# Row loads ahead of weights and of a reload, and query transposes two tiles later, in a fused graph layer

**Trace summary.** The page is one execution under the profiler, slowest core; times in us unless marked ns, Lnnn a source line. Parts: engine busy times, 40 slices in busy tenths (PEclk is TensorE's granted clock), DMA queues, the critical chain, the costliest instruction groups (busy, mean ns, idle before and its releaser), DMA issues. The chain is left out here.

```text
span 1063.1 us, 11174 instructions
## 1 busy us (share of the span) xinstructions
PE 965.2 (91%) x4330; PEld 677.8 (64%) x4331; DVE 521.0 (49%) x822; ACT 210.6 (20%) x349; POOL 69.2 (7%) x111
## 2 busy tenths in 40 slices
PE   7998999998599999999999496999999995699995
PEld 6665667665365677787785253678787783555553
DVE  3778756633686863435313164256657525122322
ACT  4010222222252433133000002022032000113120
POOL 1100000000000000000001000000000000222321
PEclk9999999999799999999999788999999997599998
DMA  9954300003202323000006734372112012823330
GB/s 284 347 169 108 2 1 1 1 1 105 84 29 91 119 58 89 15 15 30 15 15 173 188 121 149 136 241 87 43 45 87 30 59 79 295 89 125 106 103 28
DMA packets 43095, 100.00 MB, mean 94 GB/s; under 512 B 8381, under 2 KB 19110, under 8 KB 42791
## 3 DMA queue, kind: packets, MB, share of 16 engines
q1 hardware_dynamic: 30974, 62.98, 19.7%
q0 software_dynamic: 6048, 20.79, 6.6%
q10 hardware_dynamic: 6024, 15.56, 4.3%
HBM read 76.24 MB, written 29.96 MB: 100 GB/s over the span
## 5 line engine op out<-in xcount | busy, mean ns | idle before, releaser
L144 PE MATMUL ps<-mem 128*125 128x384 f32 (+1 forms) x960 | 330.6, 498 | 31.2 <-DVE mem L1342 16.9
L144 PEld LDWEIGHTS ps<-mem 128*125 128x125 f32 x960 | 178.7, 191 | 154.7 <-issue 33.1
L956 PE MATMUL ps<-mem 125*128 125x250 f32 x1200 | 255.4, 374 | 2.7 <-DVE mem L901 1.6
L956 PEld LDWEIGHTS ps<-mem 125*128 125x128 f32 x1200 | 227.2, 189 | 31.8 <-issue 2.2
L974 PE MATMUL ps<-mem 128*125 128x384 f32 x480 | 157.3, 486 | 0.7 <-ACT mem L1155 0.7
L974 PEld LDWEIGHTS ps<-mem 128*125 128x125 f32 x480 | 88.7, 187 | 63.6 <-ACT mem L1155 1.0
L901 DVE SCALAR_TENSOR_TENSOR mem<-mem 125x2500 f32<-125x2500 f32 x10 | 27.6, 2762 | 100.4 <-PE ps L956 99.9
L881 ACT ACTIVATE mem<-mem,es 125x250 f32<-125x250 f32 x100 | 42.7, 493 | 141.8 <-DVE mem L1381 60.7
L1771 PE MATMUL ps<-mem 128*128 x156 | 53.8, 503 | 1.3 <-ACT mem L1624 0.7
L1752 PE MATMUL ps<-mem 128*128 x156 | 54.3, 505 | 0.6 <-issue 0.6
L457 DVE TENSOR_TENSOR mem<-mem 128x2560 f16<-128x2560 f16 (+1 forms) x50 | 50.9, 1078 | 0.0
(11 more groups left out here) (208 smaller groups left out, 809.1 us busy)
## 6 DMA issues: line engine op xcount, KB each, us to landing
mem<-L_ffn_W SPq DMA_DIRECT2D x8, 1152.0 KB, 12.1
x_d<-mem ACTq DMA_DIRECT2D x20, 375.0 KB
mem<-L_gnn_W SPq DMA_DIRECT2D x3, 2304.0 KB, 21.3
mT_d<-mem SPq DMA_DIRECT2D x10, 375.0 KB, 2.7
mem<-x SPq DMA_DIRECT2D x10, 375.0 KB
mem<-mT_d SPq DMA_DIRECT2D x10, 375.0 KB, 14.2
mem<-x_d POOLq DMA_DIRECT2D x5, 750.0 KB, 13.7
xa_d<-mem ACTq DMA_DIRECT2D x10, 375.0 KB
```

Of the source, the lines that this page charges most:

```text
L144: last = nc.tensor.matmul(ps[:R, bank + a, 0:HALF + a * more], lhs[:, k, :], w[:, k, a * HALF:(a + 1) * HALF + a * more], start=(k == 0), ...
L956: last = nc.tensor.matmul(ps[:, n, k % 2 * 2 * R:(k % 2 + 1) * 2 * R], x_all[:R, j, k * P:(k + 1) * P], att[:R, j, :], start=(j == 0), sto ...
```

**Old kernel.**

| what | before |
|---|---|
| median of 3 runs | 1067.82 us (1066.59 to 1069.85) |
| profiled execution, its span | 1064.83 us, 1063.1 us |
| TensorE busy | 965.2 us (91%) |
| VectorE busy, ScalarE busy | 521.0 us, 210.6 us |
| TensorE busy in 240 to 270 us, and in 270 to 285 us | 21.02 of 30 us, 8.62 of 15 us |
| granted TensorE clock in 270 to 285 us | 0.61 |
| TensorE busy in 580 to 600, 600 to 620, 640 to 660 us | 16.47, 6.67, 11.05 of 20 us each |
| granted TensorE clock in the same three | 0.98, 0.51, 0.76 |
| mixer weights Wo: issued; ks row: loaded to all partitions | 253.49 us; issued 268.89 us |

**Reference program.**

```python
def gat(x, W, a_src, a_dst, b):            # twice, relu between
    h = x @ W
    e = leaky_relu((h @ a_src)[src] + (h @ a_dst)[dst], 0.2)
    w = exp(e - segment_max(e, dst)[dst])
    return segment_sum(h[src] * (w / segment_sum(w, dst)[dst])[:, None], dst) + b

q, k, v = heads(xn @ Wq + bq), heads(xn @ Wk + bk), heads(xn @ Wv + bv)
qp = exp(q @ proj - max(q @ proj)); kp = exp(k @ proj - max(k @ proj))
ctx = (qp @ (kp.T @ v)) / (qp @ kp.sum(nodes) + 1e-6)
x = x + gat(relu(gat(xn, layer 1)), layer 2) + (ctx @ Wo + bo)
x = x + experts(layernorm(x))              # top-1 of 4
```

**Modification.** Four places are touched. In the key stage, the second half of the vector products with W2 is done together with the first, the window keys are computed behind the tile's other work, and the second half of the value projection follows the transposes of Wq. In the query stage, the load of Wo is issued after the loads of the rows (sums of keys, attention vectors); the transposes of tile t-2 stand inside the projection of tile t, behind its second and fourth quarter, where those of tile t-1 stood behind it; and VectorE's first `att_dve` stands at t=9 where it stood at t=8. In the mixer stage, GpSimd's reload of round one's output (`x2_back`) waits until the row of source scores has been loaded, the columns of round two are turned after mixer tile 3 where it was tile 4, and VectorE's adds are spread otherwise among the maxima.

```diff
@@ key stage, VectorE @@
                     if t == KEYS_AT:
-                        window_keys()
                         keep_keys()
...
-                        weights_by_vectors(W2_e, arow2, vcol, 0, vc2, (0,), range(K), ald2)
+                        weights_by_vectors(W2_e, arow2, vcol, 0, vc2, (0, 1), range(K), ald2)
...
-                    if t == 2:
-                        weights_by_vectors(W2_e, arow2, vcol, 0, vc2, (1,), range(K), ald2)
+                    if t == KEYS_AT - 1:
+                        window_keys()
@@ key stage, TensorE @@
-                    project_half(XT[t], Wv_s, 4, 1).then_inc(v_mm, 1)
                     if t >= FOLD_AT:
...
                         turn_rows(WqP, t - FOLD_AT, 2)
+                    project_half(XT[t], Wv_s, 4, 1).then_inc(v_mm, 1)
@@ constants @@
-        BEST_BY, TURN_AT, SCORE_AT = 4, 5, 7
+        BEST_BY, TURN_AT, SCORE_AT, ATT_AT = 4, 5, 7, 9
-        ES2_AFTER, TURN2_AFTER = 0, 4
+        ES2_AFTER, TURN2_AFTER = 0, 3
@@ SyncE @@
                 g1.load_row_s(sp)
-                sp.dma_start(Wo_s, Wo.rearrange("(k p) n -> p k n", p=P)).then_inc(wold, 16)
...
+                sp.dma_start(Wo_s, Wo.rearrange("(k p) n -> p k n", p=P)).then_inc(wold, 16)
                 sp.dma_start(b1_row, b1.partition_broadcast(P)).then_inc(b1ld, 16)
...
-                    if t == TURN_AT - 1:
+                    if t == TURN_AT - 2:
                         g1.store_columns(sp)
                         g1.load_rows(sp)
@@ GpSimd @@
                 pool.wait_ge(g1.y_mm, 3 * B)
+                pool.wait_ge(g2.row_s_ld, 16)
@@ query stage, ScalarE @@
                     extra(t, 0)
-                    for piece in pieces[2:8]:
+                    if t >= 2:
+                        keep_qT(t - 2, 0, 0)
+                    for piece in pieces[2:6]:
+                        penalty_piece(*piece)
+                    if t >= 2:
+                        keep_qT(t - 2, 1, 1)
+                    for piece in pieces[6:8]:
                         penalty_piece(*piece)
...
-                    if t <= HOOKED:
-                        for a in range(2):
-                            keep_qT(t - 1, a, a)
@@ mixer stage, ScalarE @@
-                    if t == TURN2_AFTER + 1:
+                    if t == TURN2_AFTER + 2:
                         g2.score_act(act, 0)
@@ query stage, VectorE @@
+                    if t == ATT_AT:
+                        dve.wait_ge(mT_st[1], 16 * MT_GROUP.count(1))
+                        g1.att_dve(dve, 0)
                     shift_q(t)
...
-                    if t == SCORE_AT + 1:
-                        dve.wait_ge(mT_st[1], 16 * MT_GROUP.count(1))
-                        g1.att_dve(dve, 0)
@@ mixer stage, VectorE @@
                     g2.best_dve(dve, t)
...
-                    if t in (3, 9):
-                        add(1 + t // 9)
+                    if t in (1, 6):
+                        add(1 + t // 6)
                 g2.shift_dve(dve)
-                for t in range(3, 6):
-                    add(t)
+                add(3)
+                add(4)
                 g2.first_score_dve(dve)
-                add(6)
+                add(5)
                 g2.att_dve(dve, 0)
-                for t in range(7, T):
+                for t in range(6, T):
                     add(t)
@@ query stage, TensorE @@
+                        if quarter % 2:
+                            transpose_q(t - 2, a, a)
...
-                    if t <= HOOKED:
-                        for a in range(2):
-                            transpose_q(t - 1, a, a)
```

**Estimate beforehand.** TensorE was taken to bound the kernel, so the change was worth what it took from TensorE's idle stretches: 11 (query) + 12 (mixer) + 3 (key) - 4 (end of query) = 22 us gained, so 1046 us, range 1034 to 1057.

**After the run.** The edit cost 0.86% of the run time.

The changed kernel is slower: 1075.66 us (median of 6 runs, 1071.77 to 1079.09) against 1066.76 us (6 runs, 1063.16 to 1069.85). The ratio is 1.0086, with a 95% interval of 1.0056 to 1.0115. The profiled span went from 1063.1 to 1073.1 us.

| from | to | before, us | after, us | difference |
|---|---|---|---|---|
| start | first query projection (253.32; 256.28) | 253.32 | 256.28 | +2.96 |
| there | first block of GAT round one (364.27; 365.65) | 110.95 | 109.37 | -1.58 |
| there | mixer tile 0 (572.98; 574.35) | 208.71 | 208.70 | 0.0 |
| there | first block of GAT round two (683.15; 693.38) | 110.17 | 119.03 | +8.86 |
| there | end (1063.1; 1073.1) | 379.95 | 379.72 | -0.2 |

A forecast was written before the change was run, and what follows sets the result against it.

The forecast's parts named there:

- Net, with the clock, 12 us gained: Mixer stage: row of scores near 593 us, tile 3 starting almost at once, about 8 us standing for the columns' turn; 12 gained.
- the later wait for a load stays: Mixer stage: TensorE's 8.9 us wait for a mixer tile's load stays, as reload and W2 share the DMA.
- The crowding: Mixer stage, round two's start: held-back reload and W2, about 6 MB, make TensorE stand 30 us more: 1072 us; slower 0.04.
- The waits of 3.3 and 2.5 us should mostly go: 3 us gained: Key stage: TensorE's two waits, 3.3 and 2.5 us, should mostly go, gaining 3 us.
- 11 us gained: Query stage: of 11.7 us waiting for the first normalized query about 3 stay; clock gives back about 2; 11 gained.
- 3 us of remaining wait: Query stage: with Wo later and transposes two tiles later, about 3 us of the first normalized query's wait stays.
- 4 us lost: End of query stage: ScalarE, in the scores until 360.9 us, copies tile 6's transposes only then; 4 us lost.

**Why the prediction was wrong.**

The prediction was 1046 us, 22 us faster; the kernel took 1075.66 us, 8.9 us slower. In the profiles, 8.9 us were lost in the mixer stage and 3.0 in the key stage, and 1.6 gained in the query stage. In the mixer stage TensorE multiplies ten tiles, whose loads SyncE issues one after another. Between two of these loads SyncE stores the columns of GAT round two, which TensorE has transposed (the turn), and loads them back as rows (1.2 MB, for 125 partitions). The change turns the columns after tile 3 in place of tile 4, and holds 6.2 MB of GpSimd's loads (the reload of round one's output and W2 behind it) back until the row of scores has been loaded.

**The main cause: the mixer stage lasts until the tile whose load stands behind the columns has landed, and then as long as the tiles that are left, and the change made neither part shorter.** It turned the columns 17.2 us sooner (41.8 us after mixer tile 0 in place of 59.0), but the held-back loads now travelled with them, and from the turn to the landing of the tile behind them took 42.9 us in place of 24.7. So the landing stayed at 84.7 us (83.7 before). And with the turn after tile 3 it is tile 6 that waits there in place of tile 7, so four tiles follow (34.3 us) where three did (26.4 us). That is 119.0 us in place of 110.2, +8.9 us. The number that shows the first half: with the load of W2 alone taken out of that stretch, the 42.9 us fell to 35.2 us, the stage took 112.0 us, and the kernel 1069.29 us. Both halves together: with GpSimd's loads not held back and the turn after tile 4 again, the stage took 112.4 us and the kernel 1067.44 us, which cannot be told from the kernel before.

Point by point:

- **"Net, with the clock, 12 us gained" in the mixer stage: wrong in sign, and this is the step that failed.** The first part was right: VectorE had the row of scores earlier (at 596.5 us, forecast 593), the wait for an add fell from 16.9 to 2.8 us and TensorE stood 5.9 us for the turn, where 8 were forecast. What failed is "the later wait for a load stays". The forecast saw that the reload and W2 would share the DMA with the columns and the mixer tiles, but put this at nothing beyond the old 8.9 us; the wait became 24.2 us. And it did not work out that the earlier turn puts an earlier tile behind the columns, so that one tile more is left when that wait ends. The crowding was named as the way to a slower kernel, but with 4 chances in 100 and 30 us more of standing; TensorE's waits in the stage together grew only from 25.8 us (16.9 and 8.9) to 32.8 us (2.8, 5.9 and 24.2), and that was enough.
- **Held-back traffic is moved, not removed.** With GpSimd's loads not held back (the turn still after tile 3), the time from the turn to the landing fell from 42.9 to 29.8 us, but the row of scores was late again, and the kernel took 1075.69 us, the same as with the hold. The hold gave 12.1 us at the turn and took 13.1 us behind it. About 5 us more than the 24.7 us of the kernel before stay even then; their cause is open.
- **"The waits of 3.3 and 2.5 us should mostly go: 3 us gained" in the key stage: half right.** The second wait (five short ones for ScalarE) went. But the twelve vector products with W2, done at once on VectorE, delayed the moments of tile 4, GpSimd's work on them behind that, and the gathers of windows behind that, from 80.0 to 87.3 us. TensorE's wait for the window keys went from 3.3 to 9.5 us. With the products in two halves of six again the gathers started at 81.06 us, the wait was 3.27 us and the kernel took 1070.46 us, 5.2 us less; the stage then ended 3.4 us earlier than in the kernel before. The forecast did not follow what GpSimd does after VectorE.
- **"11 us gained" at the start of the query stage, where TensorE stood 11.7 us for the first normalized query: right in kind, smaller.** Tile 3's projection starts 29.5 us after the start of the stage, where it was 37.3 us: 7.8 us earlier. The forecast's 3 us of remaining wait became 5.04 us in another place: ScalarE's exponential of tile 1 stands ahead of the mask's evictions and waits for VectorE, which comes to tile 1 only after the sums of keys.
- **"4 us lost" at the end of the query stage, where ScalarE copies tile 6 late: right in size.** TensorE waited 3.32 us for that copy, and the projection behind it took 1.7 us longer. The stage as a whole gained 1.6 us in the profile of the changed kernel; in the six other profiles with the same query stage it took 109.1 to 111.7 us (before: 110.95), so the net gain is hardly there.

The time behind the mixer stage did not change: from the first block of round two to the end it is 379.95 us before and 379.72 us after.

**What to carry to other kernels.**

When a load is held back so that another comes first, find out what it will travel with then: here 6.2 MB moved from one wait onto the next, and the time stayed. A small store on the critical path (here 9.8 KB) should be priced by what stands in its queue and on the DMA at that moment, not by its bytes; and a load that spreads it to all partitions is not small (here 1.2 MB). And where work in a ring of buffers stops for one load, count the items that are left behind it: an earlier stop with the same end of the wait costs one item.

**What the runs showed of the hardware.**

The store of the columns of GAT round two (9.8 KB) took 5.0 to 8.5 us from its issue to the issue that waits for it when GpSimd's loads were not held back, 11.8 us beside the reload of round one's output, 14.0 us beside the reload and W2, and 25.0 and 26.5 us when two loads for mixer tile 6 stood ahead of it on SyncE's queue as well. The reload and W2 run on GpSimd's queue, the store on SyncE's: a queue of its own did not keep them apart. The Trainium skill says this on the page "DMA: Bandwidth & Descriptors", section "Issuing engines are not separate DMA queues": whichever engine starts them, DMAs "will ultimately run on the same 16 DMA engines and interleave". The trace agrees, with 14.0 us against 6.3 us for the same store.

The Trainium skill's page "DMA: Bandwidth & Descriptors", section "Queues, rings and completion order", says that a DMA engine takes the descriptors of one ring in their order; the store of 26.5 us behind two more loads agrees with that, though no run here looks into a ring.

GpSimd's order of work showed too: in the changed kernel two gathers of windows started 7.3 us later (87.33 us, where it was 80.01), since an addition of 0.19 us and a power of 0.55 us stand ahead of them and got their input late.

Even the shorter waits of TensorE can cost more than themselves, through the granted clock (1 is 2.4 GHz, 0.5 is 1.2 GHz; a mean between them is a stretch with both). In the changed kernel the 48 matmuls behind the wait of 5.85 us for the turn of the columns took 18.58 us, with a mean granted clock of 0.83 from 617 to 632 us, where 48 others ahead of it took 15.64 at 1.00. The twelve behind the wait of 3.32 us in the query stage took 5.73 us at 0.69, where twelve others took 4.04 at 1.00. It did not follow every time: in the kernel whose mixer tile 6 is loaded ahead of the columns, the twelve behind the same wait took 4.04 us, at 1.00.
